# A graph network on one core: pacing of gathers and scatter-adds in the first stage, and one activation per variance in the last

### Which function is being tuned?

```python
# x (100000, 256) f32; src, dst (25000,) i32, dst sorted; edge_weight (25000,)
def _layernorm(x, axis=-1, eps=1e-05):
    m = jnp.mean(x, axis=axis, keepdims=True)
    v = jnp.var(x, axis=axis, keepdims=True)
    return (x - m) / jnp.sqrt(v + eps)

# _L0_gnn_ref
agg = jax.ops.segment_sum(h[src], dst, num_segments=N)      # first stage
z = (1.0 + eps_gin) * h + agg
t = jax.nn.relu(_batchnorm(jnp.dot(z, W1) + b1, g1, bt1))
conv_out = jnp.dot(t, W2) + b2
out = jax.nn.relu(_batchnorm(conv_out + h, g2, bt2))
# _L1_gnn_ref
support = jnp.einsum('nd,od->no', x, W)
out = jax.ops.segment_sum(edge_val[:, None] * support[edge_col], edge_row, num_segments=N)
# reference
x = _layernorm(x + _L0_gnn_ref(x, ...))                     # last stage, and the rows that L1 gathers
x = _layernorm(x + _L1_gnn_ref(x, L1_gnn_W, src, dst, edge_weight))   # last stage
```

### What does the change do?

In the first stage ScalarE spreads the keys of group g + 2 rather than g + 1 ahead of the two evacuations of group g; `rows_x` has three buffers and not two, the own buffers of `sums` are ten and not eleven; and the gathers that are put between the adds are spread over 23 groups of adds (28 - 3 - 2) and not over 26 (28 - 2), so that they end earlier. The 17 groups ahead of the first add stay 17 (10 + 4 + 3), the loads of `xb` that wait on the adds begin one group earlier.

In the last stage ScalarE no longer writes the variance plus epsilon beside its root; VectorE's second small step makes (m2 + D * EPS) * r from the statistics, and the third step's factor takes the 1/D.

```diff
@@ -21,8 +21,8 @@
 URING = 6
 KA = 7
 KA1 = 4
-AROWS = 2
-AOWN = 11
+AROWS = 3
+AOWN = 10
 ALENT = 4
 ASEL = 2
 
@@ -277,9 +277,10 @@
                 act.wait_ge(pool_consts, 3)
                 act.wait_ge(dve_c, 1)
                 spread_keys(0)
+                spread_keys(1)
                 for g in range(NA):
-                    if g < NA - 1:
-                        spread_keys(g + 1)
+                    if g < NA - 2:
+                        spread_keys(g + 2)
                     evacuate(g, 0)
                     evacuate(g, 1)
 
@@ -321,7 +322,7 @@
                 c = early
                 for g in range(NA):
                     add(g)
-                    upto_now = early + -(-(g + 1) * (C - early) // (NA - AROWS))
+                    upto_now = early + -(-(g + 1) * (C - early) // (NA - AROWS - 2))
                     while c < min(upto_now, C):
                         gather(c)
                         c += 1
@@ -1209,7 +1210,7 @@
         an = [sb(f"an{s}", [128, EG, D], f32, ph) for s in range(EBUF)]
         wt = [sb(f"wt{s}", [128, KD, 512], f32, ph) for s in range(2)]
         est = sb("est", [128, 2, 2, EG // 2, 6], f32, ph)
-        esd = sb("esd", [128, 2, 2, 2, EG], f32, ph)
+        esd = sb("esd", [128, 2, 2, EG], f32, ph)
         ers = sb("ers", [128, 2, 2, 3, EG], f32, ph)
         ut = [ps(f"ut{s}", KD * 512, ph) for s in range(2)]
         wr = [ps(f"wr{s}", 4 * D, ph) for s in range(2)]
@@ -1303,8 +1304,7 @@
 
                     act.wait_ge(e_s[j], b + 1)
                     m2 = est[0:P, j, s % 2].rearrange("p q (e c) -> p (q e) c", c=3)[:, :, 2]
-                    nc.scalar.activation(esd[0:P, j, s % 2, 1, :], m2, ACT.Identity, bias=epsc[0:P, :], scale=1.0 / D)
-                    nc.scalar.activation(esd[0:P, j, s % 2, 0, :], m2, ACT.Sqrt, bias=epsc[0:P, :], scale=1.0 / D).then_inc(e_sd[j], 1)
+                    nc.scalar.activation(esd[0:P, j, s % 2, :], m2, ACT.Sqrt, bias=epsc[0:P, :], scale=1.0 / D).then_inc(e_sd[j], 1)
 
                 def result(b, s, P):
                     act.wait_ge(e_c[1], b * 5 + 5)
@@ -1366,21 +1366,23 @@
 
                     r, t, m = (ers[0:P, j, s % 2, i, :] for i in range(3))
                     n = 4 + j
-                    means = est[0:P, j, s % 2].rearrange("p q (e c) -> p (q e) c", c=3)[:, :, 1]
+                    rows = est[0:P, j, s % 2].rearrange("p q (e c) -> p (q e) c", c=3)
+                    means, m2 = rows[:, :, 1], rows[:, :, 2]
 
                     def first():
                         dve.wait_ge(e_sd[j], b + 1)
                         if j:
                             after(dve, e_out, b - 1)
-                        nc.vector.reciprocal(r, esd[0:P, j, s % 2, 0, :]).then_inc(e_c[j], 1)
+                        nc.vector.reciprocal(r, esd[0:P, j, s % 2, :]).then_inc(e_c[j], 1)
 
                     def second():
                         dve.wait_ge(e_c[j], b * n + 1)
-                        nc.vector.tensor_tensor(t, esd[0:P, j, s % 2, 1, :], r, ALU.mult).then_inc(e_c[j], 1)
+                        nc.vector.scalar_tensor_tensor(out=t, in0=m2, scalar=D * EPS, in1=r,
+                                                       op0=ALU.add, op1=ALU.mult).then_inc(e_c[j], 1)
 
                     def third():
                         dve.wait_ge(e_c[j], b * n + 2)
-                        nc.vector.scalar_tensor_tensor(out=t, in0=t, scalar=-0.5, in1=r,
+                        nc.vector.scalar_tensor_tensor(out=t, in0=t, scalar=-0.5 / D, in1=r,
                                                        op0=ALU.mult, op1=ALU.mult).then_inc(e_c[j], 1)
 
                     def fourth():
```

### What did one profiled run look like?

The page is one execution under the profiler, slowest core; times in us unless marked ns, Lnnn a source line. Parts: engine busy times, 40 slices in busy tenths (PEclk is TensorE's granted clock), DMA queues, the critical chain, the costliest instruction groups (busy, mean ns, idle before and its releaser), DMA issues. The chain is left out here.

```text
span 5346.5 us, 85559 instructions
## 1 busy us (share of the span) xinstructions
PE 4145.4 (78%) x27432; PEld 3085.5 (58%) x27432; DVE 3804.1 (71%) x6200; ACT 3079.1 (58%) x5451; POOL 2516.9 (47%) x1580
## 2 busy tenths in 40 slices
PE   7864448887999999999999999976666555555554
PEld 5653334444677777777777777755555455455553
DVE  2221119997778777778777777766655489999998
ACT  1211014443666666666666666644443389999999
POOL 3378860000566666666666666657777600000000
PEclk9977669998999999999999999988888877777775
DMA  9965669996555555555555555536666589999997
GB/s 396 419 150 78 97 110 407 410 410 270 217 206 209 211 211 212 210 206 208 212 212 212 207 207 208 208 110 118 118 132 158 111 332 397 393 397 394 394 398 266
DMA packets 342649, 1312.76 MB, mean 246 GB/s; under 512 B 46066, under 2 KB 98034, under 8 KB 267194
## 3 DMA queue, kind: packets, MB, share of 16 engines
q1 hardware_dynamic: 198358, 873.99, 43.1%
q0 software_dynamic: 98752, 230.92, 19.0%
q10 hardware_dynamic: 45428, 206.53, 9.5%
HBM read 821.77 MB, written 489.49 MB: 245 GB/s over the span
## 5 line engine op out<-in xcount | busy, mean ns | idle before, releaser
L803 DVE TENSOR_TENSOR tl<-tf,th 128x512 f16<-128x512 f32 (+1 forms) x784 | 1054.8, 1401 | 266.1 <-ACT th L758 266.1
L848 POOL TENSOR_TENSOR usum<-usum,ub 128x1024 f32<-128x1024 f32 x196 | 644.1, 3286 | 667.5 <-DVE ub L816 667.4
L729 PE MATMUL pc<-w2h,th 128*128 128x256 f16 x3136 | 854.8, 273 | 1.4 <-DVE ub L816 1.4
L730 PE MATMUL pc<-w2l,th 128*128 128x256 f16 x3136 | 854.8, 273 | 0.0
L731 PE MATMUL pc<-w2h,tl 128*128 128x256 f16 x3136 | 854.8, 273 | 0.0
L1274 PE MATMUL wr<-ident,wt 128*128 128x128 f32 x1568 | 317.6, 369 | 437.3 <-ACT wt L1298 437.3
L770 ACT ACTIVATE sq<-ub 128x1024 f32<-128x1024 f32 x196 | 207.2, 1057 | 778.1 <-DVE ub L816 778.1
L755 ACT ACTIVATE tf<-pt,bias,scale 128x512 f32<-128x512 f32 (+1 forms) x784 | 612.7, 781 | 9.2 <-PE pt L719 9.1
L758 ACT ACTIVATE th<-pt,bias,scale 128x512 f16<-128x512 f32 (+1 forms) x784 | 616.6, 786 | 0.0
L851 POOL TENSOR_TENSOR qsum<-qsum,sq 128x1024 f32<-128x1024 f32 x196 | 548.9, 2801 | 0.0
L419 PE MATMUL comb<-rows_x,sel 128*128 128x256 f32 x1568 | 377.4, 405 | 208.9 <-DMA rows_x<-in_x,gsrc 208.9
(11 more groups left out here) (183 smaller groups left out, 9542.3 us busy)
## 6 DMA issues: line engine op xcount, KB each, us to landing
agg<-zrows SPq DMA_DIRECT2D x198, 1024.0 KB, 10.8
xb<-in_x SPq DMA_DIRECT2D x195, 512.0 KB, 9.5
ab<-agg SPq DMA_DIRECT2D x195, 512.0 KB, 8.8
xc<-in_x SPq DMA_DIRECT2D x195, 512.0 KB, 4.9
ac<-agg SPq DMA_DIRECT2D x195, 512.0 KB, 5.9
ubuf<-ub ACTq DMA_DIRECT2D x195, 512.0 KB, 5.1
un<-ubuf SPq DMA_DIRECT2D x97, 1024.0 KB, 9.3
xn<-in_x SPq DMA_DIRECT2D x97, 1024.0 KB, 7.4
```

The costliest lines, as they stand in the source:

```text
L729: nc.tensor.matmul(o, th[s][:, k, c], w2h[:, k, :], start=(k == 0), stop=False)
L730: nc.tensor.matmul(o, th[s][:, k, c], w2l[:, k, :], start=False, stop=False)
L803: nc.vector.tensor_tensor(tl[s][:, m, 0:n], tf[:, m, 0:n], th[s][:, m, 0:n], ALU.subtract).then_inc(tl_ready, 1)
L848: nc.gpsimd.tensor_tensor(usum[0:P], usum[0:P], ub[s][0:P], ALU.add).then_inc(usum_done, 1)
```

### How long did it take before?

| | |
|---|---|
| median of three runs | 5343.04 us (5337.77 to 5345.56) |
| the profiled execution | 5348.15 us, its span 5346.5 us |
| busy share of the span | PE 78%, DVE 71%, ACT 58%, POOL 47% |
| first gather that waits for a combined group ends its wait at | 63.65 us |
| first scatter-add of `agg` | 306.62 us |
| last scatter-add of `agg` begins | 776.77 us |
| moved by DMA, GB/s, slices 4 to 11 of 40 | 78 97 110 407 410 410 270 217 |
| moved by DMA, GB/s, last 8 slices of 40 | 332 397 393 397 394 394 398 266 |

### What did the forecast say?

ScalarE was taken to pace the last stage, with VectorE (10.2 us) and DMA (10.23 us) limiting the gain. 5343 - 27 (last stage) + 0 (first stage) = 5316 us, range 5298 to 5336.

### Faster or slower?

Run time went down by 0.63%.

The kernel after takes 5310.99 us (median of 4 runs, 5302.33 to 5312.35) against 5343.82 us for the kernel before, run on the same chip; the ratio is 0.9937 with an interval of 0.992 to 0.9954. That is 33 us less. The excess lies in the stages between the first and the last, 11.5 us shorter in this trace; over the eight traces of this document they range from 3477.7 to 3489.2 us and do not follow the change.

What follows compares the result with a forecast made beforehand.

Steps and rivals of the forecast that it cites:

- The step on VectorE: Last stage: VectorE, busy 96.44 us in 100, needs 10.2 us a block, so not all of 0.40 us comes through.
- The step on DMA: Last stage: share 1.00 at 394 GB/s; at the page's 410 GB/s, 4.19 MB a block takes 10.23 us.
- the term of the last stage: Last stage: a block takes 10.27 us, 0.29 us less, in some 95 blocks: 27 us gained.
- the DMA term: Last stage: moving 4.19 MB a block at 410 GB/s takes 10.23 us.
- My way to the other side: DMA full at 394 GB/s: last stage gains nothing, joints cost some 9 us, kernel near 5348 us; slower: 0.02.
- The start of the first stage: Before the first scatter-add: gathers done when the table is zeroed, about 298 against 306.62, giving 8.6 us.
- The joints at the end of the stage: First stage's end: four waits of 3.9 us, 15.4 us, replace 6.7 us of waits; 8.7 us back.
- The net of the first stage: First stage: 8.6 us from the early start against 8.7 us back at the joints, net nothing.

Runs made afterwards that it cites:

- ScalarE and VectorE both relieved: Full change, but in the last stage ScalarE scales seven of eight rows and VectorE omits three reciprocal-refining steps: 5262.16 us against 5345.18 us for the kernel before.

### Why was the prediction right in its sign and range, and which terms were mis-sized?

**The main cause.** In the last stage ScalarE was busy without a gap, 10.56 us in the block read and 10.61 us on average, and the change takes two small activations of 0.20 us each from it. A block then takes 10.19 us, 10.23 on average; 0.38 x 98 blocks is 37 us, and the last stage became 36.6 us shorter. The kernel went from 5343.8 to 5311.0 us. With the last stage's part alone it took 5308.9 us; with the removed activation put back into a tile that nobody reads it took 5348.2 us, and the last stage 1067.8 us as against 1068.0 before. Those two runs show that ScalarE's time is the cause.

**What a small activation costs.** In the trace of the kernel before, an activation of eight elements per partition is recorded with 0.29 us and the next one begins 0.20 us after it. The Trainium skill ("VectorE: DVE Perf Modes", section "The TRN2 errata — SBUF-src ops pay a fixed extra latency per instruction") says that instructions of VectorE and ScalarE which read SBUF pay a fixed cost each, heaviest in proportion for small ones. The trace agrees: 0.20 us from start to start for 8 elements, 0.40 us for the scalings of `xn` with 256, so 32 times the elements take twice the time.

**The step on VectorE held.** I took VectorE's need from its busy share, 10.56 x 0.964 = 10.2 us, as what stops the gain short of the full 0.40 us. With one of eight rows' scaling taken off ScalarE every block took 10.18 to 10.22 us and ScalarE waited for VectorE (55.4 us in 850), so VectorE sets that floor. The change came within 0.03 us of it on average.

**The step on DMA was wrong, and the term of the last stage mis-sized.** I put a block at 10.27 us, since the page showed 410 GB/s in the Gram stage (4.19 MB a block at that rate is 10.23 us) and the share was already 1.00 at 394 GB/s. I forecast 0.29 us a block and 27 us in the last stage; it was 0.38 us and 36.6 us in the trace. About half of the 0.09 us is the start: the one block read, 10.56 us, is 0.05 us below the mean of 10.61. The other half is the 10.27 us. That the mean after is the 10.23 us of the DMA term is luck: the DMA engines were no limit at 410 GB/s. With ScalarE and VectorE both relieved they moved 426 GB/s and a block took 9.76 us. A share of 1.00 (1.01 in the last case) stood beside 394, 410 and 426 GB/s alike, so here it said nothing of the room left. My way to the other side, DMA full at 394 GB/s, rested on the same reading and is refuted by the same numbers.

**The start of the first stage was mis-sized.** I expected the first scatter-add at about 298 us, 8.6 us earlier; it came at 303.29, 3.3 us earlier. The extra buffer did what it should: 17 groups were gathered by 232 us and not by 306 us. But the add also needs the zeroed table, and GpSimd then waited 71.17 us for it. I had put the end of the zeroing at about 298 us with no row behind it. The DMA rate reaches nothing at 299.5 us in the kernel before and at 301.8 us with the change, and the add begins 1.5 us after that. That the zeroing itself ends later fits the gathers: six of them, 0.79 MB, were issued from 299.06 us on before and are now moved ahead of its end, which at some 415 GB/s is an estimated 1.9 us. No run tests this.

**The joints at the end of the stage were mis-sized by a little, with the right mechanism.** A joint is a place where one group of scatter-adds follows another with no gather in between. I expected four joints of 3.9 us in place of two waits of 6.7 us together, 8.7 us back; they were 3.15 to 3.46 us, 12.9 us together, 6.3 us back. The 3.9 us had been read at a place with two gathers between the groups. Spreading the gathers over 26 groups again, with all else of the change kept, left two waits of 0.93 and 4.20 us, and the last add came 6.9 us earlier.

**The net of the first stage.** I forecast nothing, as the early start and the joints would cancel; that part alone took 5349.9 us against 5343.2 us, ratio 1.0013 (1.0003 to 1.0022), so it costs a little. The traces show 1 to 2 us of that at the end of the stage; the rest was not located. That the total, 5316 us forecast and 5311 measured, is only 5 us off is in part luck: 9 us too little gain in the last stage stand against a loss in the first stage that was put at nothing.

### What carries over to other kernels?

When an engine is busy without a gap, its small instructions are worth their start-to-start time, and the gain ends at the busy time of the next engine in line: read that from the busy share times the present period, and take the period over many blocks and not from one. Don't take a DMA share of 1.00 as full; look for a landing time that grows or an engine that waits on a load. A buffer that lets one producer run ahead is worth only the distance to the next condition of the consumer (here the zeroed table), and work that was laid between dependent groups to fill their waits should not be used up before the last groups.

### What did the runs show of the hardware that was not expected?

- The DMA share was 1.00 in the last stage at 394, at 410 and, as 1.01, at 426 GB/s. What told the last from the others was the time from issue to landing of `un`, 9.1 us at about 410 GB/s and 26.7 us at 426, and a rate that stood still (424 to 427 GB/s in 39 slices of 20 us) where it varied before (385 to 424).
- The granted clock of TensorE, a mean of its two levels (1.2 and 2.4 GHz), rose from 0.69 to 0.80 in the window of 4600 to 4700 us, while TensorE's busy time in it fell from 58.44 to 55.30 us for more blocks. It is not what gave the gain: the shortest blocks, 9.76 us, were measured at a granted clock of 0.67.
- A group of seven scatter-adds that follows another with no gather in between finds GpSimd idle for 3.15 us where it is otherwise idle for 0.30 us between two adds, three times within 0.01 us in the kernel after (the first such joint took 3.46 us).
